# First input chunk and query-key weights swap places in the queues; key projections in halves

## The diff under test

The first input chunk is issued on ScalarE's queue, ahead of the query-key weights, and no longer on SyncE's. TensorE computes the latent ahead of the weight products. VectorE instead of ScalarE copies the products out of PSUM, and makes the first head's `q_hh`. The key projections of chunks 1 to 3 are issued as two halves of 256 columns, in another order with the pieces; the second head's queries, the first query biases and the first `values` move, and one of the two dummy matmuls ahead of `scores(0)` is dropped.

```diff
@@ sync
-            for c in range(NC):
+            for c in range(1, NC):
                 sp.dma_start(xT_sb[:, chunk(c)], xT[c]).then_inc(in_x[c], 16)
@@ gpsimd, queries_hi
-                pool.wait_ge(qhh_ok, hd + 1)
+                if hd:
+                    pool.wait_ge(qhh_ok, hd)
+                else:
+                    pool.wait_ge(qhh_dve, 1)
@@ scalar
+            act.dma_start(xT_sb[:, chunk(0)], xT[0]).then_inc(in_x[0], 16)
             act.dma_start(qw_sb[:, :], qw).then_inc(in_qw, 16)
             act.dma_start(wqr_sb[:, :, :], wqr).then_inc(in_qr, 16)
...
-            act.wait_ge(wq_ps, 1)
-            wq_out = misc[0:RB, 0:HEADS * RB].rearrange("p (h c) -> p h c", h=HEADS)
-            for r in range(2):
-                nc.scalar.copy(wq[:, :, r, 0:R], wq_out[:, :, 0:R]).then_inc(wq_ok, 1)
-            nc.scalar.copy(uw[:, :], wq_out[:, :, R]).then_inc(wq_ok, 1)
-
             act.wait_ge(cq_ps, 1)
             nc.scalar.activation(cq[:, :], ctx_ps[0:RB, 0:T], ACT.Identity, bias=bdq_sb[0:RB]).then_inc(cq_ok, 1)
             keys_hi(0)
-            queries(0)
             keys_hi(1)
+            keys_f(0)
             keys_hi(2)
-            keys_f(0)
             keys_hi(3)
             keys_f(1)
             queries(1)
@@ vector, queries_lo: waits as in gpsimd's queries_hi
+            dve.wait_ge(wq_ps, 1)
+            wq_out = misc[0:RB, 0:HEADS * RB].rearrange("p (h c) -> p h c", h=HEADS)
+            for r in range(2):
+                nc.vector.tensor_copy(wq[:, :, r, 0:R], wq_out[:, :, 0:R]).then_inc(wq_ok, 1)
+            nc.vector.tensor_copy(uw[:, :], wq_out[:, :, R]).then_inc(wq_ok, 1)
+            dve.wait_ge(q_ps, 1)
+            nc.vector.tensor_copy(q_hh[:, head_cols(0)], query_ps(0)).then_inc(qhh_dve, 1)
             queries_lo(0)
             for n in range(HP):
                 maximum(n)
-                if n == 3:
+                if n == 5:
                     dve.wait_ge(u_ps, 1)
@@ tensor
+            def keys_part(c, n):
+                pe.wait_ge(in_x[c], 16)
+                half = CH // 2
+                last = nc.tensor.matmul(bank(c)[:, n * half:(n + 1) * half], wk_sb,
+                                        xT_sb[:, c * CH + n * half:c * CH + (n + 1) * half], start=True, stop=True)
+                if n:
+                    last.then_inc(k_ps, 1)
@@ tensor, piece: waits as in gpsimd's queries_hi
+            pe.wait_ge(in_lat, 16)
+            pe.wait_ge(in_x[0], 16)
+            nc.tensor.matmul(ctx_ps[0:RB, 0:T], wdq_sb, xT_sb[:, 0:T], start=True, stop=True).then_inc(cq_ps, 1)
             pe.wait_ge(in_qw, 16)
             for h in range(HEADS):
                 last = nc.tensor.matmul(misc[0:RB, h * RB:(h + 1) * RB], uq_sb[:, h, :], uk_sb[:, h, :],
                                         start=True, stop=True)
             last.then_inc(wq_ps, 1)
-            pe.wait_ge(in_lat, 16)
-            pe.wait_ge(in_x[0], 16)
-            nc.tensor.matmul(ctx_ps[0:RB, 0:T], wdq_sb, xT_sb[:, 0:T], start=True, stop=True).then_inc(cq_ps, 1)
             keys(0)
...
             queries(0)
-            keys(1)
+            keys_part(1, 0)
             piece(0)
             piece(1)
-            keys(2)
+            keys_part(1, 1)
+            keys_part(2, 0)
+            keys_part(2, 1)
             piece(2)
             piece(3)
+            keys_part(3, 0)
+            piece(4)
+            keys_part(3, 1)
+            piece(5)
 
             pe.wait_ge(qlo_ok, 1)
             query_biases()
-            keys(3)
-            piece(4)
-            piece(5)
+            piece(6)
 
             pe.wait_ge(u_ok, 1)
             queries(1)
-            piece(6)
             piece(7)
             pe.wait_ge(in_vw, 16)
             output_weights(0, range(HEADS // 2))
-            for n in pieces_at[0][:PRE[0]]:
-                piece(n)
             pe.wait_ge(const, CONST_ALL)
             values(0)
             values(1)
+            for n in pieces_at[0][:PRE[0]]:
+                piece(n)
             pe.wait_ge(ident_ok, 1)
             pe.wait_ge(kf_ok, NC)
-            warm(bank(0), WARM_ROW)
             rows(0)
```

More of the change, by code:

```diff
@@ L177, in attention_ffn @@
         val_ps, vals_ok = sem("val_ps"), sem("vals_ok")
+        qhh_dve = sem("qhh_dve")
         q_ps, qhh_ok, qhi_ok, qlo_ok, qhm_ok, qhm_pool = (
@@ L487, in queries_lo @@
             def queries_lo(hd):
-                dve.wait_ge(qhh_ok, queries_due(hd))
+                if hd:
+                    dve.wait_ge(qhh_ok, hd)
+                else:
+                    dve.wait_ge(qhh_dve, 1)
                 nc.vector.tensor_tensor(q_hl[FEAT:P, head_cols(hd)], query_ps(hd)[FEAT:P, :], q_hh[FEAT:P, head_cols(hd)],
@@ L705, in piece @@
                 tile = hd * TT + t
-                pe.wait_ge(qhh_ok, hd + 1)
+                if hd:
+                    pe.wait_ge(qhh_ok, hd)
+                else:
+                    pe.wait_ge(qhh_dve, 1)
                 if n > 1:
```

## What the kernel has to compute

```python
# x: (1, 2048, 128) float32; 8 heads of 128, latent of 32, rotary part of 32
c_q, c_kv = x @ W_DQ + b_DQ, x @ W_DKV + b_DKV
q = concat([c_q @ W_UQ + b_UQ, c_q @ W_QR + b_QR])          # per head: 128 + 32
k = concat([c_kv @ W_UK + b_UK, x @ W_KR + b_KR])           # the rotary key is shared by the heads
v = c_kv @ W_UV + b_UV
attn = softmax(q @ k.T / sqrt(160))
x = layernorm(x + (attn @ v) @ W_O + b_O)
x = layernorm(x + (silu(x @ wg.T) * (x @ wu.T)) @ wd.T)     # wg, wu, wd: int32 / 127
```

## Where the time went without the edit

| what | value |
|---|---|
| median of 3 runs | 109.36 us (109.32 to 109.56) |
| profiled execution, own time | 109.74 us |
| its span, slowest core (all cores) | 108.0 us (106.7 to 108.0) |
| granted TensorE clock by core | 0.987 to 1.0 of full speed |
| PE / VectorE / ScalarE / GpSimd busy | 92% / 61% / 51% / 68% |
| PE busy, 10.0 to 14.0 us | 3.89 of 4.00 us |
| PE busy, 14.0 to 19.7 us | 5.58 of 5.70 us |
| DMA, 0 to 5.6 us / 7.2 to 10.0 us | 125 GB/s / 320 GB/s |
| issue to landing, `qw_sb` (264 KB) | 3.2 us |
| issue to landing, `xT_sb` (4 of 256 KB, median) | 6.5 us |

### One profiled run, no edit

One profiled execution on the slowest core, in us unless ns is written; L12 is line 12 of the kernel. 1 busy time (PEld: TensorE's weight loads), 2 busy tenths in 40 slices (PEclk: granted clock), 3 DMA queues, 4 the chain that ended last, 5 costly groups with the idle time before them and its releaser, 6 DMA issues.

```text
span 108.0 us, 2320 instructions; the slowest of 8 cores (106.7 to 108.0 us)
## 1 busy us (share of the span) xinstructions
PE 98.9 (92%) x867; PEld 70.8 (66%) x867; DVE 66.3 (61%) x157; ACT 54.7 (51%) x81; POOL 73.2 (68%) x86
## 2 busy tenths in 40 slices
PE   6969999999989999999999999999999999997920
PEld 2334536865885787597688669759877869562910
DVE  5201969387779669569957956975882020955551
ACT  3235672762575397267249427715734847911400
POOL 2027359809999969959977996996899899302020
PEclk9999999999999999999999999999999999999999
DMA  2999800010000000000000000000000000000001
GB/s 51 199 268 305 285 15 6 0 31 0 0 6 0 0 0 6 3 1 0 3 7 3 0 0 1 0 6 1 0 0 6 0 0 0 6 0 0 0 3 49
DMA packets 5983, 3.41 MB, mean 32 GB/s; under 512 B 4273, under 2 KB 5011, under 8 KB 5972
## 3 DMA queue, kind: packets, MB, share of 16 engines
q1 hardware_dynamic: 5784, 2.96, 11.6%
q10 hardware_dynamic: 188, 0.30, 0.9%
HBM read 2.88 MB, written 0.13 MB: 28 GB/s over the span
## 4 chain that ended last, share of the span: by engine, by line
PE 70%; DMA 9%; issue 7%; DVE 7%; SPq 1%; POOLq 1%; POOL 1%; DVEq 0%
PE mscore L714 16%; PE ctx_ps L759 14%; PE score L750 13%; PE score L751 13%; DMA xT_sb<-in_xT 5%; DVE mx_part L472 4%; DMA q_hm<-shift 4%; PE score L650 3%; PE misc L822 3%; PE ctx_ps L672 2%; PE misc L657 2%; PE score L664 1%; SPq L264 1%; PE mscore L766 1%; DVE shift L484 1%
## 5 line engine op out<-in xcount | busy, mean ns | idle before, releaser
L472 DVE TENSOR_REDUCE mx_part<-mscore 128x1 f32<-128x512 f32 x64 | 41.2, 686 | 16.0 <-PE mscore L714 15.4
L341 POOL TENSOR_TENSOR p_half<-p_f 128x512 f32<-128x512 f32 x30 | 38.4, 1281 | 5.3 <-ACT p_f L438 5.3
L438 ACT ACTIVATE p_f<-score 128x1024 f32<-128x1024 f32 x32 | 32.2, 1026 | 14.4 <-PE score L751 13.6
L750 PE MATMUL score<-q_hl,k_hi 128*128 128x256 f32 x128 | 32.4, 288 | 0.5 <-DMA q_hm<-shift 0.5
L751 PE MATMUL score<-q_hm,k_lo 65*128 65x256 f32 x128 | 31.8, 284 | 0.0
L750 PEld LDWEIGHTS score<-q_hl,k_hi 128*128 128x128 f32 x128 | 24.4, 191 | 2.5 <-DMA q_hm<-shift 1.0
L714 PE MATMUL mscore<-k_hi,q_hh 128*128 128x512 f32 x64 | 25.0, 440 | 1.0
L751 PEld LDWEIGHTS score<-q_hm,k_lo 65*128 65x128 f32 x128 | 24.4, 191 | 0.6
L350 POOL TENSOR_TENSOR p_fold<-p_half 128x256 f32<-128x256 f32 x30 | 22.3, 743 | 2.4
L759 PE MATMUL ctx_ps<-p_f,vals 128*32 128x256 f32 x256 | 18.9, 382 | 0.0
L714 PEld LDWEIGHTS mscore<-k_hi,q_hh 128*128 128x128 f32 x64 | 11.0, 189 | 9.3 <-issue 8.6
(11 more groups left out here) (108 smaller groups left out, 89.7 us busy)
## 6 DMA issues: line engine op xcount, KB each, us to landing
xT_sb<-in_xT SPq DMA_DIRECT2D x4, 256.0 KB, 6.5
vw_sb<-in_vw SPq DMA_DIRECT2D x1, 708.0 KB, 8.9
wint<-in_ffw SPq DMA_DIRECT2D x1, 576.0 KB, 10.3
qw_sb<-in_qw ACTq DMA_DIRECT2D x1, 264.0 KB, 3.2
q_hm<-shift SPq DMA_DIRECT2D x14, 0.5 KB, 2.0
den<-ctx_sb SPq DMA_DIRECT2D x14, 0.5 KB, 2.0
resid<-in_x SPq DMA_DIRECT2D x1, 128.0 KB, 8.9
out<-resid SPq DMA_DIRECT2D x2, 64.0 KB, 1.6
```

The lines of the kernel that those rows point to most:

```text
L341: nc.gpsimd.tensor_tensor(p_half[g % 4][:, :], p_f[g % NP][:, 0:2 * T], p_f[g % NP][:, 2 * T:4 * T], ALU.add).then_inc(half_ok, 1)
L438: nc.scalar.activation(p_f[g % NP][:, :], score[g % 2][:, :], ACT.Exp, scale=SCALE).then_inc(pf_ok, 1)
L472: nc.vector.reduce_max(mx_part[:, hd * TT + t, c:c + 1], bank(4 + n % 2), AX.X).then_inc(piece_max, 1)
L750: nc.tensor.matmul(o, k_hi2[:, kt], q_hl[:, head_cols(hd)], start=True, stop=False)
```

## Measured

Change in run time: +2.7%.

The time went from 109.34 to 112.71 us (medians of 4 runs each; 112.09 to 113.25 with the change): ratio 1.0269, interval 1.0235 to 1.0304. The change made the kernel slower, to 3.1 us above the forecast and outside its range.

The account below looks back on a forecast made before the run. TensorE was taken to bound the first 20 us once its inputs landed. First queries 0.2 to 0.8 us later, less a 0.32 us dummy matmul, reordering zero, gave +0.2 us in the middle: 109.6 us, range 108.6 to 110.4 us.

Parts of the forecast that it names:

- The first chunk lands near 4 us, and the latent leaves the path: Front end: the first input chunk, moved ahead, lands near 4 us, taking the latent projection (0.59 us) off the path.
- The weights, second in their queue, land at 7.1 to 7.7 us: Front end: query-key weights, issued near 1.2 us in second place, take 5.9 to 6.5 us and land at 7.1 to 7.7 us.
- The first queries start 0.2 to 0.8 us later: Front end on TensorE: the first queries start at 9.0 to 9.6 us instead of 8.79 us.
- The copies cost VectorE what they cost ScalarE, under the first keys: Behind the weight products: three copies cost VectorE about ScalarE's 0.79 us, while the first chunk's keys (1.1 us) fill TensorE.
- The new order of halves and pieces counts zero, and a dummy matmul of 0.32 us less is a gain: Before the first scores: reordering key halves and pieces counts zero; one dropped dummy matmul takes 0.32 us from the chain.
- The stages behind hand the delay on: After the front end: later stages, bound by TensorE, pass on the sum of -0.1 to +0.5 us, +0.2 us in the middle.

## Afterwards

### Why the prediction was wrong

The main cause: with the first chunk ahead of them, the query-key weights landed 6.6 us after their issue instead of 3.2 us, because behind the chunk they shared the DMA engines with the later chunks on the other queue. TensorE stood idle for them, and the whole front end began later; on some cores its clock then fell to half on top. With the later chunks, and all behind them on their queue, held back until the weights had landed, and nothing else changed, the kernel took 109.43 us, the time of before (ratio 0.9996). With the swap undone and all else kept it took 109.38 us (0.9999). With the swap alone it took 1.2% more in two of four executions; in the two others one core was late besides, at a mean clock of 0.964 and 0.966, and they took 113.35 and 113.69 us.

The forecast was +0.2 us, slower being its likeliest outcome; the direction came out, the size (+3.4 us) did not, and two steps made it so: the start of the first queries, and what follows behind it.

- *The first chunk lands near 4 us, and the latent leaves the path.* Right: 0.74 + 3.3 us, and the latent ran right behind the opening dummy matmuls.
- *The weights, second in their queue, land at 7.1 to 7.7 us.* Nearly: 7.8 us on the slowest core (1.20 + 6.61), with TensorE able to start on them between 7.5 and 8.1 us over the cores. But the reason was only half of it, so the near hit is partly luck. Second place alone does not cost 6 us: in second place, with the chunks on the other queue held, the weights took 3.2 to 4.6 us. The Trainium skill's page "DMA: Bandwidth & Descriptors" says in "Issuing engines are not separate DMA queues" that transfers started by different engines run on the same 16 DMA engines and interleave. The traces agree, by 6.6 us with the chunks under way against 4.6 us without, each on the slowest core.
- *The first queries start 0.2 to 0.8 us later.* This term was too small. On core 7, the slowest before, they went from 8.79 to 10.04 us, 1.25 us; the weights let TensorE start at 8.08 us there instead of at 7.7 us at the latest, and 0.2 us was a wait for GpSimd's copies of the rotary weights, which stand third in the queue and were not in the sum. On cores 0, 2 and 3 they went from 7.5 to 7.9 us to 9.3 to 9.5 us. The prediction took one core's landing of the chunk, the latest, for that of all eight. With the swap alone and no late core the kernel took 110.8 us, +1.3 us, so this step by itself leads past the forecast range of 108.6 to 110.4 us.
- *The copies cost VectorE what they cost ScalarE, under the first keys.* Right: 0.90 us against 0.79 us, covered.
- *The new order of halves and pieces counts zero, and a dummy matmul of 0.32 us less is a gain.* Right in its small size: without the swap the ratio is 0.9999, so the two together gave nothing. From the first queries to the first scores core 7 took 10.79 us instead of 10.91 us; by that the new order cost some 0.2 us of the 0.32 us (an estimate, as no run changed the order alone).
- *The stages behind hand the delay on.* This is the step that failed most. It took the wait as a later start and nothing more, and gave the clock no term. Before, TensorE idled 0.87 us there and kept 2.4 GHz; in the change's profiled execution it idled 1.77 and 1.73 us on two cores, and these were then granted 0.50 of the clock, to about 15 us. That made the first keys 2.08 instead of 1.12 us, and on the slowest core it is about 2.8 of 3.5 us of span. The Trainium skill's page "TensorE: Matmul & The Clock Gate" says in "Part 1: The HAM clock gate" that the clock has two states, half after the array was idle and full after it was busy, and nothing between. The traces agree in the two levels, 0.50 and 1.00; but both cores stayed at 0.50 for 6.8 us while TensorE was busy, and after the swap alone a longer wait, 1.97 us, left the clock at 1.00.

That the clock acts is shown by the two traced cores and by filling the wait: a core with a mean clock of 0.964 to 0.968 is in four of the eight executions with the swap and no fill, and in none of the thirteen with one. How much of the median it makes is less certain. With the wait filled by eight dummy matmuls, or by two in float32, the change took 1.65% and 1.39% more than before instead of 2.69%, and no clock fell in the front of the traced executions. But a fill brought a loss of its own: in six of its thirteen executions one core ended at 110.7 to 112.0 us with a mean clock of 0.983 to 0.985. The one of these with a trace, with eight dummies, shows a transfer of 0.5 KB that landed 1.2 us late, a wait of 1.42 us and half the clock for 3.4 us behind it. With five dummies the traced execution lost 1.7 us to the same transfer without a fall, and the time was 2.46% over.

The change's other three executions have no trace. In the one of 113.22 us two cores lie at 0.965 and 0.968, as in the traced one; in those of 112.20 and 112.09 us the slowest cores, at 110.4 and 110.3 us, lie at 0.985, and what they met stays open. The late start is shown as the cause that all share; the split of the rest stays open.

### What to carry to other kernels

Moving a transfer to the head of a queue makes another one late: count all bytes in flight on every queue until the first stage can run, not only the places in one queue, and hold back on a semaphore what is needed last. Here that gave the loss back and no more, as TensorE then waited for the held chunks. Before TensorE is made to wait at a new place, ask how long it will be idle there on the core that is served last, and what its clock is worth behind it. In a program on eight cores read the start of the chain on all of them: the slowest core of one execution is one draw.

### What was not expected of the hardware

- The clock fell on two of eight cores after waits of 1.77 and 1.73 us and held on the six others, whose longest was 1.52 us; after the swap alone it held through a wait of 1.97 us. Behind a late transfer in the middle of the kernel it fell after a wait of 1.42 us with eight dummy matmuls and held through 1.7 us with five. The length of the wait alone did not decide it.
- A first chunk of 256 KB at the head of its queue took 2.8 to 4.1 us over the cores of the changed kernel, and up to 7.9 us as one of several: the three later chunks took 6.5 to 7.8 us in the median of each core, 2.9 to 4.4 us when they were held back.
- A row of 0.5 KB landed after 3.05 to 3.50 us instead of 2.0 to 2.1 us on the four of 64 traced cores on which an instruction block was read 0.9 to 1.0 us behind the row's start. The Trainium skill's page "Runtime: NRT & Kernel Launch" says in "Instruction fetch mechanics" that each engine's instructions come in blocks of 16 KiB by a DMA queue of their own while the engine works on. The trace agrees, by 0.02 MB in one packet on an instruction queue; here it was a small data transfer that seems to have paid for the reading.
